# Norms of the first two layers in halves of four tiles, the keys' weights loaded first, and unit-matrix products in TensorE's waits

## The chip, the cores and the metric

The kernel runs on one core of a Trainium2 chip. The metric is device time in microseconds (us) of one execution, and the median over runs is compared. TensorE multiplies matrices, VectorE (DVE in the profile), ScalarE (ACT) and GpSimd (POOL) do the elementwise work, and SyncE (SP) issues nearly all DMA transfers. All five run their own instruction lists and wait for each other on semaphores.

## The reference, cut to what matters

Four layers work on `x`, 2 sequences of 1024 tokens, 128 features each. Every layer is

```python
xn = layernorm(x)                 # mean and variance over the 128 features
s  = attention_L(xn)              # 8 to 16 heads of 64, causal in layers 0, 1, 3
g  = silu(ffn_L(xn))
x  = x + s * g
```

Layers 0, 1 and 3 have softmax attention with 16 heads (layer 0 with rotary position coding and 4 key heads, layer 3 with one key head), layer 2 has an attention among features. The feed-forward parts: layer 0 and layer 3 send each token to 2 of 8 experts with a capacity, layer 1 has 8 small gated experts and a shared one computed densely, layer 2 has three chained ternary products.

## The kernel before, in words

Tokens lie in 16 tiles of 128. One list, built by hand in `whole_order`, holds the steps of the whole program (`od.items`); each engine's program walks that list and does its own part of every step, so the list's order is the order on every engine. `Order.add` also hands out the eight PSUM banks from pools in the order of the list. Products that must be nearly exact split both factors into a rounded part and a rest (`wsp` for weights: ScalarE copies the rounded part, VectorE subtracts; `xT` for the normed tokens) and need three matmuls, `mm3`.

A layer begins with the norm of tiles 0 to 7: `ln1` (VectorE: `bn_stats`, L1895, `bn_aggr`, L1898, and the variance plus epsilon, L1900), `lnr` (ScalarE: logarithm and exponential), `ln2` (VectorE: a Newton step in four small instructions and one more, then half of the normed tiles; ScalarE the other half, L1269), and `xT` for two groups of four tiles (TensorE transposes, L868, ScalarE copies, VectorE subtracts). Tiles 8 to 15 follow later inside the attention (`late_norm`). Then come the first head pair's keys `k`, queries `q` and values `v`, twice (two chunks `c` of 512 tokens). In layer 0 each `k` and `q` needs on VectorE `rts` (L1937), the product with the cosine (L1941) and their sum (`radd`, L1948), then ScalarE's rounded part (`khi`, `qhi`) and VectorE's rest (`klo`, `qlo`), and copies by DMA (`kA`, `qA`). The row maxima (`max`, VectorE L1984 and L1995) follow, and then the loop over 16 pairs (`STEPS`). The three attentions end in `close`, `div` and `out`; `out` adds two head pairs, four matmuls for each, and the second four wait for VectorE's `z`. A `barrier` stops all engines, and the feed-forward part begins: in layers 0 and 3 `cols` (tokens of one expert transposed), `up` and `down`; in layer 1 `f1g`, `f1u`, `f1w`, `f1d`; in layer 2 `f2g`, `f2h`, `f2d`. After layer 0's experts and another barrier, `get` loads the results, and `comb`, `sil`, `xup` make the new `x`, of which layer 1's norm is taken.

The first loads stand on SyncE's queue in this order: tokens 0 and 1 (`xld`), unit matrix, mask and indices (`const`), four pieces of the queries' weights, tokens 2 and 3, the keys' and values' weights, six constants of the attention (`ald`: cosine, sine, biases, output weights) and the router's constants. VectorE's first step is `const`, which waits for three of them. `k` and `q` of layer 0 wait for all six loads of `ald`.

Of the kernel before, what the change touches and what calls it, by code (L numbers as in the profile page):

```python
# [24 lines left out]

PIECES = {0: (("Wq", 0, 512, "wq"), ("Wq", 512, 512, "wq"), ("Wq_rot", 0, 512, "rq"), ("Wq_rot", 512, 512, "rq"),
# [35 lines left out]
class Own:  # L62
# [9 lines left out]
    def settle(self):  # L72
# [322 lines left out]

def norm_order(L, h):
    return [("ln1", L, h), ("lnr", L, h), ("ln2", L, h)] + [("xT", L, g) for g in (2 * h, 2 * h + 1)]
# [78 lines left out]
def whole_order():  # L476
    od = Order()
    od.extend([("xld", 0), ("xld", 1), ("const",)] + [("wld", 0, i) for i in range(4)] + [("xld", 2), ("xld", 3)])
    od.extend([("wld", 0, i) for i in range(4, 7)] + [("ald", 0), ("rtld", 0)])
    od.extend(norm_order(0, 0))  # L480
    od.extend([("wsp", 0, i) for i in range(len(PIECES[0]))])
    attention_order(od, 0, behind_first(), late_norm(0))
    od.extend([("early", 0, 0), ("early", 0, 1)] + [("xrows", 0, u) for u in range(2)] + [("barrier", 0)])
    expert_order(od, 0)
    od.add("barrier", 1)
    od.extend([("get", 0, g) for g in range(4)])
    od.extend(update_order(0, (0, 1)) + norm_order(1, 0))
    rows = update_order(0, (2, 3))
    attention_order(od, 1, router_order(1), [[("rtld", 1)], rows[4:5], rows[5:6]] + late_norm(1), [rows[0:1], rows[1:2], [], rows[2:4]])
    od.extend([("early", 1, 0), ("early", 1, 1), ("barrier", 2)])  # L490
    first_ffn_order(od)
    layer2_order(od)
    od.extend([("k", 3, 0, 0, 0), ("q", 3, 0, 0, 0), ("barrier", 4)])
    attention_order(od, 3, router_order(3), [[("ald", 3)], [("rtld", 3)]] + late_norm(3) + [[("sn", 3, 1)], [], [("snt", 3, 1)]])
    od.extend([("early", 3, 0), ("early", 3, 1)] + [("xrows", 3, u) for u in range(3)] + [("barrier", 5)])
    expert_order(od, 3)
    od.extend([("get", 3, g) for g in range(4)])
    for g in range(5):
        od.extend([("comb", 3, g)] if g < 4 else [])
        od.extend([("sil", 3, g - 1), ("xup", 3, g - 1), ("st", g - 1)] if g else [])  # L500
    return od
# [184 lines left out]
def signals(nc, ctx):  # L686

    s = Box()
# [27 lines left out]

    s.x_in, s.const_in, s.rt_in, s.a_in, s.w_raw = some("x_in", 4), one("const_in"), one("rt_in"), one("a_in"), some("w_raw", 7)
    s.zx, s.zy = {0: one("zx0"), 3: one("zx3")}, {0: one("zy0"), 3: one("zy3")}
# [9 lines left out]
class Plan:  # L728


    def __init__(self, od, s):
        self.od, self.s = od, s
        self.chunks = [(L, b, p, c) for L in ATT for b in range(2) for p in range(8) for c in range(2)]
        self.first = {L: min(i for i, ch in enumerate(self.chunks) if ch[0] == L) for L in ATT}
        self.turned = [it for it in od.items if it[0] in ("q", "k") and it[1] == 0]
        self.tiles = {L: [it for it in od.items if it[0] == "score" and it[1] == L] for L in ATT}
        self.parts = {it: i for L in ATT for i, it in enumerate(self.tiles[L])}
        self.heads, used = {}, [0] * 4
        self.key_items = [it[1:] for it in od.items if it[0] == "khi"]
        for it in od.items:  # L740
            if it[0] == "k" and it[4] == 0:
                L, b, kp = it[1:4]
                for h in [2 * kp, 2 * kp + 1] if L != 3 else [0]:
                    slot = b if L == 3 else h % 4
                    self.heads[L, b, h] = slot, used[slot]
                    used[slot] += 1
        self.adds, n = {}, 0
# [88 lines left out]
def tensor_program(nc, m, s, pl):  # L836
    od, P = pl.od, nc.tensor
# [5 lines left out]
    def mm3(out, lh, ll, rh, rl, start, stop):  # L843
        mm(out, lh.bitcast(FR), rh.bitcast(FR), start, False)
        mm(out, ll.bitcast(FR), rh.bitcast(FR), False, False)
        return mm(out, lh.bitcast(FR), rl.bitcast(FR), False, stop)

    def run(eng):
        phase = 0
        for item in od.items:  # L850
# [6 lines left out]
            if item in od.bank:  # L857
                b, uses, _ = od.bank[item][0]
                ps = m.bank[b]
            L = k[0] if k else None  # L860
            if kind == "xT":
                L, g = k
                w.wait_ge(s.const, 1)
                w.wait_ge(s.xn_v, 4 * od.nth("ln2", L, g // 2))
                w.wait_ge(s.xn_a, 4 * od.nth("ln2", L, g // 2))
                w.wait_ge(s.free[b], uses)
# [105 lines left out]
            elif kind == "close":  # L972
                L, bb, p, c = k
                a = m.A[L]
                w.wait_ge(s.acc, pl.adds[k + (4 * c + 3,)])
                w.wait_ge(s.free[b], uses)
# [3 lines left out]
            elif kind == "out":  # L980
# [136 lines left out]
            elif kind == "a2g":  # L1117
                bb, = k
                w.wait_ge(s.xn_v, 4 * od.nth("ln2", 2, bb))
                w.wait_ge(s.xn_a, 4 * od.nth("ln2", 2, bb))  # L1120
                w.wait_ge(s.free[b], uses)
# [110 lines left out]
def scalar_program(nc, m, s, pl):  # L1232
# [4 lines left out]
    def run(eng):  # L1237
        phase = 0
        for item in od.items:
# [17 lines left out]
            elif kind in ("lnr", "aln1"):  # L1257
                lo, h = 8 * k[-1], 8 * k[-1] + 8
                if k not in ((0, 1), (1, 1), (3, 1)):
                    S.preload_act_table_set("natural_log_exp_and_others")  # L1260
# [4 lines left out]
            elif kind == "ln2":  # L1265
                L, h = k
                w.wait_ge(s.shift, od.nth(*item))
                for n in range(8 * h + 1, 8 * h + 8, 2):
                    S.activation(m.xf[:, n, :], m.x[:, n, :], AF.Identity, bias=m.vc[:, n:n + 1], scale=m.vb[:, n:n + 1]).then_inc(s.xn_a, 1)  # L1269
# [285 lines left out]
def gpsimd_program(nc, m, s, pl, d, xgd, yd):  # L1555
# [4 lines left out]
    def run(eng):  # L1560
        phase = 0
        for item in od.items:
# [62 lines left out]
            elif kind == "resid":  # L1625
                g = k[0]
                sl = slice(4 * g, 4 * g + 4)
                w.wait_ge(s.xn_v, 4 * od.nth("ln2", 2, g // 2))
                w.wait_ge(s.xn_a, 4 * od.nth("ln2", 2, g // 2))
                w.wait_ge(s.a2_bias, g // 2 + 1)  # L1630
# [18 lines left out]
def sync_program(nc, m, s, pl, d, out, xgd, yd, nd):  # L1649
# [11 lines left out]
    def run(eng):  # L1661
        phase = 0
        for item in od.items:
# [5 lines left out]
            elif kind == "xld":  # L1669
                g = k[0]  # L1670
                Y.dma_start(m.x[:, 4 * g:4 * g + 4, :], xv[:, 4 * g:4 * g + 4, :]).then_inc(s.x_in[g], 16)
            elif kind == "const":
                Y.dma_start(m.ident[:], d["c_ident"]).then_inc(s.const_in, 16)
                Y.dma_start(m.maskQ[:, 384:512], d["c_maskQ"]).then_inc(s.const_in, 16)
# [169 lines left out]
def vector_program(nc, m, s, pl):  # L1844
# [16 lines left out]
    def run(eng):  # L1861
        phase = 0
        for item in od.items:
# [9 lines left out]
            if kind == "const":  # L1873
                w.wait_ge(s.const_in, 48)
                V.memset(m.maskQ[:, 0:384], 0.0)
# [8 lines left out]
            elif kind in ("ln1", "aln1"):  # L1884
                lo, h = 8 * k[-1], 8 * k[-1] + 8
                src, eps = m.x, 1e-6 if kind == "aln1" else 1e-5
                if kind == "ln1":
                    if k[0] == 0:
                        w.wait_ge(s.x_in[2 * k[1]], 16)
                        w.wait_ge(s.x_in[2 * k[1] + 1], 16)  # L1890
                    else:
                        w.wait_ge(s.xup, od.nth("xup", k[0] - 1, 2 * k[1] + 1))
                if kind == "ln1":
# [7 lines left out]
            elif kind == "ln2":  # L1901
                L, hf = k
                lo, h = 8 * hf, 8 * hf + 8
                w.wait_ge(s.root, od.step["ln1", L, hf])
                newton(lo, h)
# [612 lines left out]
```

## Time and profile before

| what | value |
|---|---|
| median of 3 runs | 2054.17 us (2050.78 to 2054.45) |
| profiled execution | 2061.33 us, its span 2059.5 us |
| mean granted clock of TensorE | 0.961 of full speed |
| TensorE busy | 1879.4 us, 91% of the span |
| VectorE, GpSimd, ScalarE busy | 67%, 60%, 47% |

Busy time of TensorE says how much of the span it had a matmul in hand, not how fast it went: at a granted clock of 0.50 (1.2 GHz instead of 2.4 GHz) the same matmul is busy for nearly twice the time. A time in brackets in a row of the trace is the idle time of the engine ahead of the instruction, with what ended it.

### The profile page before, as it was taken

To read this page: it belongs to the slowest core of one execution; us is meant where nothing else is said; L and a number is where in the kernel's file an instruction comes from. 1 tells how busy PE (TensorE), PEld (TensorE's weight loads), DVE (VectorE), ACT (ScalarE), POOL (GpSimd) and SP (SyncE) were. 2 spreads that over 40 slices of the span, in tenths; PEclk is the share of its full clock that TensorE was granted. 3 is DMA by queue.
4 is the path that set the end of the run, shared out by engine and by line. 5 is a ranking of instruction groups with operands and counts; after the bars stand their busy time and mean duration, and the time that the engine had idled before them with its cause. 6 is when DMAs were issued, how large, how long until landed. Compare 5 with 4: busy or idle time off the path is not lost.

```text
span 2059.5 us, 31304 instructions
## 1 busy us (share of the span) xinstructions
PE 1879.4 (91%) x9714; PEld 1241.4 (60%) x9714; DVE 1383.7 (67%) x3813; ACT 965.7 (47%) x2004; POOL 1232.9 (60%) x1600
## 2 busy tenths in 40 slices
PE   4899999999995899999999989998889999888985
PEld 3555556656594566666666567887556665445554
DVE  7787778777443676666667556456678888776733
ACT  2435444454454555555554534555344544444443
POOL 1668976767735267677678710011357777788743
PEclk9999999999997899999999989999899999999998
DMA  5335222131162434434434220000322322222233
GB/s 145 88 93 146 56 71 50 44 83 39 31 195 67 99 73 112 98 78 108 98 83 103 64 85 21 1 12 4 89 54 56 73 62 63 72 64 75 55 108 102
DMA packets 125966, 155.54 MB, mean 76 GB/s; under 512 B 21880, under 2 KB 66200, under 8 KB 125544
## 3 DMA queue, kind: packets, MB, share of 16 engines
q1 hardware_dynamic: 121704, 145.42, 28.5%
q0 software_dynamic: 4096, 8.12, 1.2%
q8 instruction: 78, 1.28, 0.2%
q14 instruction: 88, 0.72, 0.1%
HBM read 47.84 MB, written 17.40 MB: 32 GB/s over the span
## 4 chain that ended last, share of the span: by engine, by line
PE 60%; POOL 12%; DVE 12%; issue 10%; ACT 4%; DMA 1%; POOLq 0%; SPq 0%; DVEq 0%; ACTq 0%
PE P L841 59%; POOL acc L1604 5%; POOL yd L1621 3%; DVE P L1995 2%; POOL xg L1612 2%; POOL pr L1582 2%; POOL acc L1601 1%; ACT pr L1363 1%; DVE mx L1984 1%; DVE mx L2005 1%; PE P L926 1%; DMA xg<-xs,sidx 1%; DVE qB L1956 1%; PE P L868 1%; DVE bst L1895 0%
## 5 line engine op out<-in xcount | busy, mean ns | idle before, releaser
L1604 POOL TENSOR_TENSOR acc<-acc,pr 128x512 f32<-128x512 f32 (+3 forms) x768 | 678.1, 906 | 61.5 <-ACT pr L1363 37.1
L1363 ACT ACTIVATE pr<-P 128x512 f32<-128x512 f32 (+1 forms) x768 | 396.2, 567 | 312.2 <-PE P L841 306.6
L841 PE MATMUL P<-pr,vt 128*64 128x512 f32 (+3 forms) x2304 | 433.4, 501 | 17.9 <-POOL pr L1582 17.8
L841 PE MATMUL P<-qA,kA 128*128 128x512 f32 (+2 forms) x1024 | 395.7, 390 | 28.6 <-ACT pr L1363 23.1
L1582 POOL TENSOR_SCALAR_AFFINE_SELECT pr<-pr 128x256 f32<-128x256 f32 x384 | 157.9, 411 | 360.4 <-ACT pr L1363 257.0
L841 PE MATMUL P<-qB,kB 128*128 128x512 f32 (+2 forms) x1024 | 367.9, 365 | 0.0
L841 PE MATMUL P<-kA,qA 128*128 128x512 f32 (+2 forms) x1152 | 312.1, 373 | 18.0 <-DVE rd L2043 4.3
L841 PEld LDWEIGHTS P<-qA,kA 128*128 128x128 f32 x1024 | 194.4, 190 | 154.1 <-issue 73.4
L1984 DVE TENSOR_REDUCE mx<-P 128x1 f32<-128x512 f32 x384 | 244.7, 684 | 53.5 <-PE P L841 51.8
L841 PEld LDWEIGHTS P<-pr,vt 128*64 128x64 f32 x2304 | 142.4, 138 | 222.6 <-issue 150.2
L841 PEld LDWEIGHTS P<-kA,qA 128*128 128x128 f32 x1152 | 193.5, 195 | 124.3 <-issue 67.1
L1995 DVE CUSTOM_DVE_ANT_0 P<-P,maskQ 128x128 f32<-128x128 f32 (+3 forms) x384 | 178.0, 520 | 106.3 <-PE P L841 102.5
L1601 POOL TENSOR_TENSOR acc<-pr,pr 128x384 f32<-128x384 f32 x192 | 218.6, 1150 | 35.4 <-ACT pr L1363 35.2
L841 PEld LDWEIGHTS P<-qB,kB 128*128 128x128 f32 x1024 | 194.9, 190 | 20.9
L1995 DVE CUSTOM_DVE_ANT_0 P<-P,maskQ,mx 128x128 f32<-128x128 f32 (+3 forms) x384 | 188.7, 554 | 12.0 <-PE P L841 9.5
L1358 ACT ACTIVATE pr<-P 128x512 f32<-128x512 f32 x192 | 86.3, 489 | 135.6 <-PE P L841 128.3
L2042 DVE SCALAR_TENSOR_TENSOR P<-P,rd 128x512 f32<-128x512 f32 x96 | 66.6, 693 | 81.5 <-ACT rd L1376 81.5
L841 PE MATMUL P<-xh,weights 128*128 128x512 f32 (+2 forms) x336 | 112.7, 417 | 4.5 <-DVE mx L1995 1.9
L1621 POOL DMA_INDIRECT yd<-y,ni x64 | 62.5, 976 | 84.5 <-DVE y L2273 69.5
L841 PE MATMUL P<-acc,ones 128*64 128x512 f32 x384 | 103.6, 617 | 8.9 <-POOL acc L1604 5.3
L1995 DVE DVE_READ_ACCUMULATOR2_ANT mx<- 128x1 f32 x768 | 108.3, 141 | 0.0
L841 PE MATMUL P<-wo,z 128*128 128x128 f32 x768 | 96.4, 279 | 8.1 <-DVE z L2049 8.1
(348 smaller groups left out, 2695.7 us busy)
## 6 DMA issues: line engine op xcount, KB each, us to landing
qA<-hq SPq DMA_DIRECT2D x384, 128.0 KB
kA<-stage SPq DMA_DIRECT2D x158, 128.0 KB
qB<-qB SPq DMA_DIRECT2D x96, 128.0 KB, 2.4
kB<-stage SPq DMA_DIRECT2D x79, 128.0 KB, 2.4
nr<-null_share SPq DMA_DIRECT2D x64, 128.0 KB
yd<-in_c_zero SPq DMA_DIRECT2D x32, 128.0 KB, 2.8
w<-in_L_W SPq DMA_DIRECT2D x16, 256.0 KB, 6.0
xg<-xg SPq DMA_DIRECT2D x24, 129.0 KB
```

What stands on the lines that cost most here:

```text
L841: return P.matmul(out, lhs, rhs, start=start, stop=stop)
L868: t = P.transpose(ps[:, j * 128:j * 128 + 128], m.xf[:, 4 * g + j, :], m.ident[:])
L1358: S.activation(a.pr[slot][:, :, 512 - wide:512], src, AF.Exp, scale=0.125).then_inc(s.free[b], 1)
L1363: S.activation(a.pr[slot][:, r, 512 - wide:512], m.bank[b][:, 512 - wide:512], AF.Exp, scale=0.125).then_inc(s.free[b], 1)
L1582: G.affine_select(tile, tile, [[0, 2], [1, 128]], ALU.is_ge, 0.0, 0, -1).then_inc(s.sel, 1)
L1601: G.tensor_tensor(acc[:, sl], p0[:, sl], pt[:, sl], ALU.add).then_inc(s.acc, 1)
L1604: G.tensor_tensor(acc[:, sl], acc[:, sl], pt[:, sl], ALU.add).then_inc(s.acc, 1)
L1612: G.indirect_dma_start(xgd[L], bass.IndirectOffsetOnAxis(ap=r.sidx[:, i // 2, i % 2:i % 2 + 1], axis=0), r.xs[i % 2][:], None).then_inc(s. ...
L1621: G.indirect_dma_start(yd[L], bass.IndirectOffsetOnAxis(ap=e.ni[u % 4][0:wide, t:t + 1], axis=0), e.y[u % 4][0:wide, t, :], None).then_inc ...
L1984: V.reduce_max(mx[:, 8 + j:9 + j], ps[:, 0:wide], X).then_inc(s.free[b], 1)
L1995: top = V.tensor_tensor_reduce(tile, tile, m.maskQ[:, 512 - wide:512], 1.0, least, ALU.add, ALU.max, mx[:, j:j + 1])
L2042: chain(V.scalar_tensor_tensor(out=m.bank[b][:], in0=m.bank[b][:], scalar=-1.0, in1=y[:], op0=ALU.mult, op1=ALU.mult))
```

## The change

- The norm's steps can take four tiles at a time (`norm_tiles`, `norm_items`). Layer 0's and layer 1's first eight tiles are normed as two such halves; the other layers and the late halves stay at eight.
- Layer 0: the keys' weights and their turned twin are loaded first, then the first halves of the queries' weights, then `ald`, the other weights, mask and indices, tokens 2 and 3. The unit matrix has its own semaphore. Weight pieces are split where they are needed; the last two behind the second chunk's values. `const` on VectorE moves behind the first chunk's values. The first `k` and its sum stand ahead of the second group's `xT`.
- Layer 1: the update of token group 0 comes first, its norm's statistics begin ahead of group 1's update, and `k` and `q` of the first chunk stand ahead of the second group's `xT`.
- `idle(n, item)` has TensorE multiply the unit matrix with itself n times (128x128, f32) into the bank that `item` will fill, ahead of the waits of ten steps (`IDLE`) and between the two halves of the last `out` of each of the three attentions (`IDLE_OUT`). The product is overwritten. Ahead of `xT` of layer 1 the idle products wait for `comb` of group 1.

```diff
-PIECES = {0: (("Wq", 0, 512, "wq"), ("Wq", 512, 512, "wq"), ("Wq_rot", 0, 512, "rq"), ("Wq_rot", 512, 512, "rq"),
-              ("Wk", 0, 256, "wk"), ("Wk_rot", 0, 256, "rk"), ("Wv", 0, 256, "wv")),
+PIECES = {0: (("Wk", 0, 256, "wk"), ("Wk_rot", 0, 256, "rk"), ("Wq", 0, 512, "wq"), ("Wq_rot", 0, 512, "rq"),
+              ("Wv", 0, 256, "wv"), ("Wq", 512, 512, "wq"), ("Wq_rot", 512, 512, "rq")),
...
+IDLE = {("max", 1, 0, 0, 0, 0, 0, 0): 3, ("max", 3, 0, 0, 0, 0, 0, 0): 3, ("f1g", 0, 0): 7,
+        ("f2h", 0, 0, 0): 7, ("f2h", 1, 3, 0): 8, ("cols", 0, 0): 3, ("cols", 3, 0): 3, ("up", 0, 0, 0): 5,
+        ("up", 3, 0, 0): 3, ("xT", 1, 0): 10}
+IDLE_OUT = {0: (7, ("up", 0, 0, 0)), 1: (7, ("f1g", 0, 0)), 3: (9, ("up", 3, 0, 0))}
...
+def norm_tiles(kind, *k):
+    if kind == "aln1":
+        return 8 * k[0], 8 * k[0] + 8
+    L, h, *c = k
+    return (8 * h + 4 * c[0], 8 * h + 4 * c[0] + 4) if c else (8 * h, 8 * h + 8)
+def norm_items(L, h, c):
+    return [(kind, L, h, c) for kind in ("ln1", "lnr", "ln2")]
...
+    def idle(n, item):
+        b, uses, _ = od.bank[item][0]
+        w.wait_ge(s.free[b], uses)
+        for _ in range(n):
+            mm(m.bank[b][:, 0:128], m.ident[:], m.ident[:], True, True)
...
+            if item in IDLE:
+                if kind == "xT":
+                    w.wait_ge(s.const, 1)
+                    w.wait_ge(s.comb, od.nth("comb", 0, 1))
+                idle(IDLE[item], item)
...
                 for chunk, pair in both:
+                    if pair == p and k[1:] == (1, 7, 1):
+                        idle(*IDLE_OUT[L])
                     w.wait_ge(*pl.weighed(*chunk))
...
-    od.extend([("xld", 0), ("xld", 1), ("const",)] + [("wld", 0, i) for i in range(4)] + [("xld", 2), ("xld", 3)])
-    od.extend([("wld", 0, i) for i in range(4, 7)] + [("ald", 0), ("rtld", 0)])
-    od.extend(norm_order(0, 0))
-    od.extend([("wsp", 0, i) for i in range(len(PIECES[0]))])
-    attention_order(od, 0, behind_first(), late_norm(0))
+    od.extend([("xld", 0), ("idld",), ("xld", 1)] + [("wld", 0, i) for i in range(4)] + [("ald", 0)])
+    od.extend([("wld", 0, i) for i in range(4, 7)] + [("cld",), ("xld", 2), ("xld", 3), ("rtld", 0)])
+    od.extend(norm_items(0, 0, 0) + [("ln1", 0, 0, 1), ("wsp", 0, 0), ("wsp", 0, 1), ("xT", 0, 0), ("lnr", 0, 0, 1), ("ln2", 0, 0, 1)])
+    od.extend([("wsp", 0, 2), ("wsp", 0, 3), ("k", 0, 0, 0, 0), ("radd", 0, "k", 0, 0, 0), ("xT", 0, 1), ("khi", 0, 0, 0, 0),
+               ("klo", 0, 0, 0, 0), ("wsp", 0, 4)])
+    attention_order(od, 0, behind_first(), late_norm(0), [[("const",)], [], [("wsp", 0, 5)], [("wsp", 0, 6)]])
...
-    od.extend(update_order(0, (0, 1)) + norm_order(1, 0))
+    od.extend(update_order(0, (0,)) + [("comb", 0, 1)] + norm_items(1, 0, 0)[:1] + [("sil", 0, 1), ("xup", 0, 1)])
+    od.extend(norm_items(1, 0, 0)[1:] + [("ln1", 1, 0, 1), ("xT", 1, 0)] + norm_items(1, 0, 1)[1:])
+    od.extend([("k", 1, 0, 0, 0), ("khi", 1, 0, 0, 0), ("klo", 1, 0, 0, 0), ("q", 1, 0, 0, 0), ("xT", 1, 1)])
```

## Rows read from the trace of the kernel before

**Rows 1.** The page, part 4: engines' shares of the chain that ended last.

```profile
PE 60%; POOL 12%; DVE 12%; issue 10%; ACT 4%; DMA 1%; POOLq 0%; SPq 0%; DVEq 0%; ACTq 0%
```

**Rows 2.** Windows: stretch, length, busy time by engine, TensorE's granted clock (PEclk), DMA.

```profile
566.00:576.00 10.00, 7.25 (x28) 6.49 (x27) 3.99 (x15) 5.89 (x11) 0.00 (x0) 0.50 0.74 211
...
1194.00:1204.00 10.00, 7.68 (x22) 5.90 (x23) 2.84 (x6) 3.17 (x8) 0.53 (x1) 0.50 0.56 172
...
1416.00:1419.00 3.00, 2.66 (x6) 2.15 (x7) 2.20 (x4) 1.91 (x2) 0.00 (x0) 0.50 0.00 0
1447.00:1456.50 9.50, 9.50 (x29) 6.65 (x29) 7.31 (x23) 1.63 (x6) 0.00 (x0) 0.50 0.39 89
1986.00:1996.00 10.00, 6.78 (x25) 5.59 (x26) 4.12 (x16) 4.24 (x8) 0.00 (x0) 0.50 0.42 121
577.00:640.00 63.00, 62.64 (x506) 62.10 (x505) 26.78 (x105) 35.50 (x82) 33.94 (x35) 1.00 0.45 136
```

**Rows 3.** The chain, first 40 us: start, length, what.

```profile
5.87 1.51 DVE bst L1895 x8
...
8.08 1.23 DVE va L1900
...
12.62 1.96 PE P L868 x8
...
24.82 0.74 DVE rts L1937
...
29.04 0.66 DVE rts L1937
...
36.99 0.13 DVE P L1995
```

**Rows 4.** DMA issues of the first 80 us: the tokens; last column us to landing.

```profile
x<-in_x SPq DMA_DIRECT2D x4, 256.0 KB, 4.4
```

**Rows 5.** Timeline: matmuls behind the waits that get idle products, [idle before <-releaser].

```profile
565.14 1.27 PE L841 MATMUL P<-wo,z 128*128 128x128 f32 x8 [2.45 <-DVE z L2049]
...
570.49 0.66 PE L841 MATMUL P<-xth,w1h 128*128 128x384 f32 x1 [1.91 <-DVE w1l L2239]
...
1193.91 1.94 PE L841 MATMUL P<-wo,z 128*128 128x128 f32 x8 [2.45 <-DVE z L2049]
...
1198.17 0.76 PE L841 MATMUL P<-xh,gh 128*128 128x512 f32 x1 [2.32 <-DVE gl L2302]
...
1282.31 7.30 PE L841 MATMUL P<-hs,hw 128*128 128x512 f32 x24 [2.35 <-issue]
...
1416.34 4.43 PE L841 MATMUL P<-hs,hw 128*128 128x512 f32 x12 [2.98 <-DVE hs L2351]
...
1445.15 0.74 PE L841 MATMUL P<-kA,qA 128*128 128x256 f32 x4 [1.25 <-DMA qA<-hq]
...
1987.09 2.07 PE L841 MATMUL P<-wo,z 128*128 128x128 f32 x8 [3.19 <-DVE z L2049]
...
1993.16 0.60 PE L841 MATMUL P<-xth,w1h 128*128 128x308 f32 x1 [1.30 <-DVE w1l L2239]
```

**Rows 6.** Timeline, 577 us: f32 matmuls of 128x128, one behind the other.

```profile
577.05 2.84 PE L841 MATMUL P<-w,h 128*128 128x128 f32 x24
```

**Rows 7.** Timeline: layer 1's start, from `comb` to the first maxima.

```profile
658.08 1.14 DVE L2282 SCALAR_TENSOR_TENSOR xf<-xl,wk,xf 128x128 f32<-128x128 f32 x4 [1.51 <-DMA xl<-yd]
...
667.76 1.94 PE L868 MATMUL P<-ident,xf 128*128 128x128 f32 x8 [23.27 <-ACT xf L1269]
...
675.05 2.53 SPq L1724 DMA_DIRECT2D qA<-hq  x4
...
679.90 0.36 PE L841 MATMUL P<-kA,qA 128*128 128x256 f32 x1 [1.51 <-DVE z L1965]
```

**Rows 8.** Timeline: ScalarE's work behind layer 1's barrier and in layer 2's norm.

```profile
1202.46 0.62 ACT L1470 CAST selr<-sel 8x512 fp32r<-8x512 f32 x1 [2.25 <-DMA sel<-in_c_sel]
...
1287.38 1.65 ACT L1269 ACTIVATE xf<-x,vc,vb 128x128 f32<-128x128 f32 x4 [0.60 <-DVE vc L1906]
```

More of the change, by code:

```diff
@@ L715, in signals @@
     s.pool, s.kqz, s.radd, s.sel, s.acc, s.ab0, s.resid = one("pool_step"), one("kqz"), one("radd"), one("sel"), one("acc"), one("ab0"), one("resid")
-    s.x_in, s.const_in, s.rt_in, s.a_in, s.w_raw = some("x_in", 4), one("const_in"), one("rt_in"), one("a_in"), some("w_raw", 7)
+    s.id_in, s.x_in, s.const_in, s.rt_in, s.a_in, s.w_raw = one("id_in"), some("x_in", 4), one("const_in"), one("rt_in"), one("a_in"), some("w_raw", 7)
     s.zx, s.zy = {0: one("zx0"), 3: one("zx3")}, {0: one("zy0"), 3: one("zy3")}
@@ L746, in __init__ @@
                     used[slot] += 1
+        self.normed, n = {}, 0
+        for it in od.items:
+            if it[0] == "ln2":
+                lo, hi = norm_tiles(*it)
+                n += (hi - lo) // 2
+                self.normed |= {(it[1], g): n for g in range(lo // 4, hi // 4)}
         self.adds, n = {}, 0
@@ L860, in run @@
             L = k[0] if k else None
+            if item in IDLE:
[3 more added lines that the diff above has]
+                idle(IDLE[item], item)
             if kind == "xT":
                 L, g = k
-                w.wait_ge(s.const, 1)
-                w.wait_ge(s.xn_v, 4 * od.nth("ln2", L, g // 2))
-                w.wait_ge(s.xn_a, 4 * od.nth("ln2", L, g // 2))
+                w.wait_ge(s.id_in, 16)
+                w.wait_ge(s.xn_v, pl.normed[L, g])
+                w.wait_ge(s.xn_a, pl.normed[L, g])
                 w.wait_ge(s.free[b], uses)
@@ L974, in run @@
                 a = m.A[L]
+                w.wait_ge(s.const, 1)
                 w.wait_ge(s.acc, pl.adds[k + (4 * c + 3,)])
@@ L1118, in run @@
                 bb, = k
-                w.wait_ge(s.xn_v, 4 * od.nth("ln2", 2, bb))
-                w.wait_ge(s.xn_a, 4 * od.nth("ln2", 2, bb))
+                w.wait_ge(s.xn_v, pl.normed[2, 2 * bb])
+                w.wait_ge(s.xn_a, pl.normed[2, 2 * bb])
                 w.wait_ge(s.free[b], uses)
@@ L1257, in run @@
             elif kind in ("lnr", "aln1"):
-                lo, h = 8 * k[-1], 8 * k[-1] + 8
-                if k not in ((0, 1), (1, 1), (3, 1)):
+                lo, h = norm_tiles(*item)
+                if k not in ((0, 1), (1, 1), (3, 1), (0, 0, 1), (1, 0, 1)):
                     S.preload_act_table_set("natural_log_exp_and_others")
@@ L1265, in run @@
             elif kind == "ln2":
-                L, h = k
+                lo, hi = norm_tiles(*item)
                 w.wait_ge(s.shift, od.nth(*item))
-                for n in range(8 * h + 1, 8 * h + 8, 2):
+                for n in range(lo + 1, hi, 2):
                     S.activation(m.xf[:, n, :], m.x[:, n, :], AF.Identity, bias=m.vc[:, n:n + 1], scale=m.vb[:, n:n + 1]).then_inc(s.xn_a, 1)
@@ L1627, in run @@
                 sl = slice(4 * g, 4 * g + 4)
-                w.wait_ge(s.xn_v, 4 * od.nth("ln2", 2, g // 2))
-                w.wait_ge(s.xn_a, 4 * od.nth("ln2", 2, g // 2))
+                w.wait_ge(s.xn_v, pl.normed[2, g])
+                w.wait_ge(s.xn_a, pl.normed[2, g])
                 w.wait_ge(s.a2_bias, g // 2 + 1)
@@ L1671, in run @@
                 Y.dma_start(m.x[:, 4 * g:4 * g + 4, :], xv[:, 4 * g:4 * g + 4, :]).then_inc(s.x_in[g], 16)
-            elif kind == "const":
-                Y.dma_start(m.ident[:], d["c_ident"]).then_inc(s.const_in, 16)
+            elif kind == "idld":
+                Y.dma_start(m.ident[:], d["c_ident"]).then_inc(s.id_in, 16)
+            elif kind == "cld":
                 Y.dma_start(m.maskQ[:, 384:512], d["c_maskQ"]).then_inc(s.const_in, 16)
@@ L1873, in run @@
             if kind == "const":
-                w.wait_ge(s.const_in, 48)
+                w.wait_ge(s.const_in, 32)
                 V.memset(m.maskQ[:, 0:384], 0.0)
@@ L1901, in run @@
             elif kind == "ln2":
-                L, hf = k
-                lo, h = 8 * hf, 8 * hf + 8
-                w.wait_ge(s.root, od.step["ln1", L, hf])
+                lo, h = norm_tiles(*item)
+                w.wait_ge(s.root, od.step[("ln1",) + k])
                 newton(lo, h)
```

10 lines of the change are left out of this document (4 added, 6 removed).

## The prediction

> **What bounds the kernel now.** I read the chain that ended last first, then the windows for TensorE's clock, then the timeline at each place that the change touches. The chain runs through TensorE for 60% of the span and through VectorE for 12% [rows 1]. In the long loops TensorE never rests: in layer 0's experts it is busy 62.64 of 63 us, at full clock (2.4 GHz) [rows 2]. So a stage that begins earlier moves all that follows. The change touches the exceptions. At the start the chain lies on VectorE, link by link, until the first maxima at 36.99 [rows 3]. At the seams between stages TensorE waits 1.25 to 3.19 us for other engines [rows 5], and then works at the lower clock (1.2 GHz, 0.50) for up to 10 us: 566 to 576, 1194 to 1204, 1986 to 1996 [rows 2].
>
> **Price of an idle product.** An f32 matmul shows as two records: four matmuls of `out` are eight of them [rows 5]. Back to back at full clock 24 records take 2.84 us [rows 6], so one idle product costs 0.24 us. At the lower clock eight records take 1.94 us [rows 5], 0.48 us a product at most. 3, 5, 7, 8, 9 and 10 products cost 0.7, 1.2, 1.7, 1.9, 2.1 and 2.4 us, or twice that.
>
> **Layer 0's start.** Today the statistics begin at 5.87, and 2.21 us later, for eight tiles, the variance's step begins, which takes 1.23 [rows 3]. From then (9.31) to the transposes it is 3.3 us, of which ScalarE's four tiles are 4 x 0.41 [rows 3, 8]. New, with the first tokens landed at 4.2 (an estimate: pieces need 4.4 us in the median with others ahead of them [rows 4]; 3.7 to 5.2 possible): 1.1 for four tiles' statistics and 1.2 for the step give 6.5, then 3.3 less two tiles (0.8) give 9.0. Four transposes (half of 1.96 [rows 3]), a copy of 0.62 [rows 8] and a subtraction of at most 0.74 (any pass over 512 columns, as `rts` [rows 3]) give 11.4: there the first `k` can start on TensorE. The second half's norm runs meanwhile: from ScalarE's copy (10.6) the same 2.5 to 13.1, then the roundings of two query pieces on ScalarE, 2 x 0.62, and the last subtraction, 15.1. `k`'s six matmuls are hidden behind that. VectorE's work on one `k` or `q`, with ScalarE's share, takes 24.82 to 29.04 less the values' 0.74, so 3.5 us [rows 3]. `k`: 18.6; a small split: 19.0; `q` and values (4.2): 23.2; the two memsets of `const`, which now stand here, 0.5 (an estimate, less than one such pass): 23.7. The second chunk's `rts` thus moves from 29.04 to 23.7, by 5.3. From there to the maxima it is 7.95 us as before, plus the last two weight splits, 2 x 0.74: 33.1 instead of 36.99. Gain 3.8. If the variance's step, a few elements wide, takes next to nothing instead of 1.23, up to 1.2 more; with the tokens a microsecond later, 1.0 less: 2.5 to 5.0. What is moved past on SyncE's queue (mask, indices, tokens 2 and 3) is needed by the maxima and the late norm, 10 us later or more. What is late next is VectorE again, whose list is full up to the maxima.
>
> **Layer 1's start.** `comb` of group 1 ends at 659.22, the transposes begin at 667.76 [rows 7]. Of these 8.5 us, statistics of four tiles (1.1), two tiles on ScalarE (0.8) and two passes of group 1's update (1.4, now done while ScalarE loads its table and takes the roots) leave the path; `comb` of group 1, now behind group 0's update, comes 0.6 later. So the transposes begin at about 664.7, 3.0 earlier, and `k` waits for four, not eight, of them, 1.0 less. Against that, `k`'s copy stands behind the second half's norm on ScalarE, which gives back about 0.9. The queries' copies to `qA`, on which the first maxima wait, so leave at about 672 instead of 675.05 and the maxima start 3.1 earlier than 679.90 [rows 7]. The ten idle products begin at 659.8 and, at the lower clock, end at 664.2 to 664.6: just covered; without the cover they cost what they overrun. They should have the clock up for `k`, `q` and the values. I count 0.4 for that in the maxima's phase (0 to 2.0: VectorE is the other limit there). Together 3.5.
>
> **The seams.** Three `out`: 7, 7 and 9 products (1.7, 1.7, 2.1) lie inside waits of 2.45, 2.45 and 3.19 [rows 5]. Their second halves take 1.27, 1.94 and 2.07 today and about 1.0 at full clock: 0.25, 0.95 and 1.05 gained, on the path, as VectorE's last sum and the barrier wait for them.
> Layer 0's experts: three products ahead of `cols` (0.7) are covered as ScalarE must first load a table and round a weight; five ahead of `up` (1.2) lie in a wait of 1.91 [rows 5]. From 570.49 to 576 `up` runs at half clock [rows 2, 5]; full clock would save 2.75; I take 2.0, as ScalarE and the first weights must keep up. The tail behind the experts shifts with them.
> Layer 3's experts, likewise: 1993.16 to 1996, half of 2.85 is 1.4, idle products inside 1.30 [rows 2, 5].
> Layer 1's feed-forward: seven products (1.7) in what the barrier leaves of 2.32, about 1.5 [rows 5]: 0.15 lost. 1198.17 to 1204 could save 2.9, but ScalarE waits for a load until 1202.46 [rows 8] and empties no bank before. I take 0.5 (0 to 1.5). With `out`: 1.3.
> Layer 2: seven products in 2.35 ahead of the first `f2h` [rows 5]; but the second group's transposes wait for ScalarE's normed tiles until 1289.03 [rows 8], so of some 1.6 us only 0.3 stays. Eight products in 2.98 ahead of the last chunk's [rows 5], where 2.9 us at half clock follow (1416.3 to 1419.2) and TensorE alone is the limit: 1.4.
> Layer 3's maxima: three products (0.7) in 1.25 [rows 5]. The clock was at 0.50 from 1447 to 1456.5 [rows 2]; VectorE, busy 7.3 of these 9.5, is near its own limit: 0.5 (0 to 2.0).
>
> A row speaks against all this: at 1445.15 TensorE had waited only 1.25 us, and from 1447 on it was at the lower clock all the same [rows 2, 5]. The Trainium skill (TensorE: Matmul & The Clock Gate, Part 1, "A second HAM failure mode") says that short idles between groups of matmuls can be enough to make the clock swing. By that rule filled waits that still leave some 0.3 to 1.1 us empty may fall too, and the sum would be that of the second rival instead of the one below; the trace agrees with it at 1447.
>
> **Sum.** 3.8 + 3.5 + (0.25 + 2.0) + 1.3 + 0.3 + 1.4 + 0.5 + (1.05 + 1.4) = 15.5. The profiled execution, 2061.3, becomes 2045.8; its distance to the median of the runs, 7.1, is left as it is: 2054.2 - 15.5 = 2038.7 us.
>
> **Rivals.**
> First, the constants come late. `k` of layer 0 waits for six loads (`ald`), which now stand behind 1.3 MB of tokens and weights (512, 64, 256 and 512 KB by their shapes); no row shows when they land, only that at 24.82 they were there. If they land around 18 and not by 15.1, the start's gain shrinks to about 0.9: 2041.6.
> Second, the clock falls anyway. Then only the orders gain, 3.8 + 3.1, and idle products run at 0.48: ahead of `cols` and `up`, 1.5 and 1.3 us more than the waits hold; ahead of `f1g`, 1.4. 6.9 - 4.2 = 2.7: 2051.5. For: 1447. Against: 577 to 640 and the f32 records in it at 1.00 [rows 2, 6].
> Third, slower: the idle products stand on the path. 75 of them at 0.24 are 17.9 us; TensorE works its list in order, and whatever of them is left when the awaited data come delays it. Were all on the path, 2054.2 - 6.9 + 17.9 = 2065.2. The point from which it decides is 11 of the 17.9 uncovered. Against: the waits they stand in add up to more [rows 5, 7].
>
> **Chances.** Forecast 0.64, first rival 0.19, second 0.12, third 0.05. The best ends of all terms (5.0, 5.1, 3.0, 2.5, 0.5, 1.5, 2.0, 2.5) add up to 22.1: 2032.1. Range 2030.5 to 2050; outside it lie the third rival and most of the second. 0.2% is 4.1 us, about what a measurement of this kernel can tell from no change; the second rival stays within it in the main. Faster 0.87, same 0.08, slower 0.05.
>
> **What would show it.** In the profile after: the first maxima near 33 and 4 us less up to layer 0's loop; layer 1's first maxima about 3 us sooner after `comb`; eight records of the last `out` in about 1.1 us each time; granted clock 1.00 where rows 2 has 0.50, save perhaps in the maxima's phases. Wrong it would be if `rts` of the first `k` waits for a load, if the clock falls between the idle products and the work, or if a matmul behind them starts later than what it waits for.

## The result, and the profile after

The change made the kernel faster, but by half of what was forecast: 2047.95 us in the median of 8 runs (2045.77 to 2053.33) against 2054.96 us of the kernel before (8 runs), a ratio of 0.9963 [0.9953, 0.9972], where 2038.7 had been said. A second set of 11 runs gave 0.9968 [0.9959, 0.9978]. That is 6.6 to 7.6 us instead of 15.5. TensorE's mean granted clock rose from 0.963 (11 runs of the kernel before) to 0.973.

The profiled execution took 2048.59 us, its span is 2046.9 us: 12.6 us under the profiled span of before. First the start. The chain, to be read against [rows 3]:

```profile
3.67 0.88 DVE bst L1936 x4
...
4.99 0.30 DVE va L1941
...
6.18 3.16 DVE vc L1899
...
10.77 1.10 PE P L905 x4
...
16.82 0.66 DVE rts L1977
...
25.53 0.60 DVE rts L1977
...
34.69 0.21 DVE P L2035
```

The tokens landed at 3.67 instead of 4.2 and the step on the variance took 0.30 us instead of 1.2, both better than forecast. Then one step of the Newton iteration on 128x4 numbers took 3.16 us, where its neighbours take 0.16. From there all went as forecast, some 1.7 us late: the first `rts` stood at 16.82 instead of 15.1, that of the second chunk at 25.53 instead of 23.7. The first maxima came 2.4 us sooner than before (VectorE's timeline has them at 34.61), not 3.8.

The seams, timeline, against [rows 5]:

```profile
561.52 1.16 PE L867 MATMUL P<-wo,z 128*128 128x128 f32 x8 [0.89 <-DVE z L2089]
...
566.80 0.41 PE L867 MATMUL P<-xth,w1h 128*128 128x384 f32 x1 [0.69 <-DVE xtl L2285]
...
1180.62 1.16 PE L867 MATMUL P<-wo,z 128*128 128x128 f32 x8 [0.89 <-DVE z L2089]
...
1184.18 0.48 PE L867 MATMUL P<-xh,gh 128*128 128x512 f32 x1
...
1267.31 2.06 PE L867 MATMUL P<-hs,hw 128*128 128x512 f32 x8 [0.84 <-DVE hs L2385]
...
1401.46 0.73 PE L867 MATMUL P<-hs,hw 128*128 128x512 f32 x2 [1.54 <-DVE hs L2391]
...
1971.74 1.16 PE L867 MATMUL P<-wo,z 128*128 128x128 f32 x8 [1.18 <-DVE z L2089]
...
1976.93 0.38 PE L867 MATMUL P<-xth,w1h 128*128 128x308 f32 x1 [0.43 <-DVE xtl L2285]
...
1981.95 0.63 PE L867 MATMUL P<-xth,w1h 128*128 128x308 f32 x1 [2.67 <-DVE w1l L2279]
```

The second half of every `out` takes 1.16 us; about 1.1 had been said. Where a bracket stands, the idle products ended before what they stood ahead of, and 0.43 to 1.54 us of waiting are left; ahead of `f1g`, of layer 1's first transposes and of the two first maxima nothing is left. The last row is new: TensorE waits 2.67 us for the second unit (the next block of tokens) of layer 3's experts. The windows, against [rows 2]; layer 0's experts end earlier now, at 636.98, so theirs is moved with them:

```profile
562.00:572.00 10.00, 8.47 (x67) 8.09 (x66) 5.01 (x21) 6.91 (x14) 0.00 (x0) 1.00 0.70 202
...
573.30:636.30 63.00, 61.23 (x494) 60.59 (x494) 27.09 (x105) 35.88 (x81) 36.38 (x37) 1.00 0.45 138
...
1181.00:1191.00 10.00, 7.72 (x41) 5.70 (x41) 4.57 (x9) 4.73 (x10) 0.53 (x1) 1.00 0.68 217
...
1401.00:1404.00 3.00, 2.54 (x11) 2.12 (x12) 2.20 (x4) 1.92 (x2) 0.00 (x0) 1.00 0.02 5
...
1424.00:1433.00 9.00, 8.84 (x36) 7.45 (x36) 4.12 (x17) 1.54 (x4) 2.37 (x3) 0.62 0.87 194
...
1972.00:1980.00 8.00, 6.03 (x41) 4.93 (x40) 2.19 (x7) 3.51 (x7) 0.00 (x0) 1.00 0.41 113
1981.00:1988.00 7.00, 6.05 (x26) 6.05 (x27) 2.52 (x12) 3.17 (x7) 0.00 (x0) 0.52 1.06 310
```

At the seams the clock is at 1.00 where it was at 0.50, until the wait at 1981.95; behind it TensorE works at 0.52. Around layer 3's first maxima (1428.87) it is low as before, 0.62 on the mean from 1424 to 1433. And in layer 0's experts TensorE, busy for 62.64 of 63 us before, is busy for 61.23 now.

Where the 12.6 us came from, read as the lead of one instruction over its twin of before: 2.4 us at the first maxima, 3.6 at layer 0's last `out`, 12.1 at layer 1's first maxima (667.82 against 679.90 [rows 7]), 14.0 at `f1g`, 16.3 at layer 3's first maxima and 16.3 at the end of layer 3's last `out`. So there this pair of profiles lay 16.3 us apart, more than the forecast's 15.5. At the last `w,h` (the matmuls of `down`) 12.2 are left: layer 3's experts took back 4.1. The chain shows how:

```profile
1974.09 1.77 SPq L1837
1975.91 3.61 DMA b<-in_L_b
1981.95 7.59 PE P L867 x36
1990.32 0.72 issue
1991.04 0.78 POOL yd L1661
```

SyncE's issue of the second small load behind the barrier took 1.77 us (0.43 in the kernel before), the third load landed 3.61 us behind its own issue, ScalarE and VectorE waited for it, the clock fell, and 36 matmuls took 7.59 us. From 1991 on the chain runs over GpSimd's scatters, one behind the other, which nothing on TensorE shortens.

### The profile page after: what moved, and what is told of

Same layout as the page of the kernel before. It is cut to its first block, busy times and chain, and to the rows that moved or that the text cites. A ratio compares the mean times of both kernels' runs of the same rounds, so it can differ in the third digit from the quotient of the medians.

```text
span 2046.9 us, 31623 instructions
## 1 busy us (share of the span) xinstructions
PE 1884.8 (92%) x9864; PEld 1249.3 (61%) x9864; DVE 1387.3 (68%) x3825; ACT 965.0 (47%) x2008; POOL 1232.5 (60%) x1600
## 4 chain that ended last, share of the span: by engine, by line
PE 58%; POOL 12%; DVE 12%; issue 10%; ACT 4%; DMA 2%; SPq 1%; POOLq 0%; DVEq 0%; ACTq 0%
PE P L867 57%; POOL acc L1644 5%; POOL yd L1661 3%; DVE P L2035 2%; POOL pr L1622 2%; POOL xg L1652 1%; POOL acc L1641 1%; ACT pr L1403 1%; DVE mx L2024 1%; DVE mx L2045 1%; DMA qA<-hq 1%; PE P L963 1%; DVE qB L1996 1%; DMA xg<-xs,sidx 0%; DVE bst L1936 0%
```

## Experiments

**The kernel before once more, and the two halves of the change alone.** The kernels: unchanged; with `IDLE = {}` and no idle product in `out`; and the old orders with `idle`, `IDLE` and `IDLE_OUT` put in.

```diff
-IDLE = {("max", 1, 0, 0, 0, 0, 0, 0): 3, ...}
+IDLE = {}
...
-                    if pair == p and k[1:] == (1, 7, 1):
-                        idle(*IDLE_OUT[L])
```

> The kernel before, unchanged, for a second profile and more times. Theory A (the profiled execution that the forecast's terms were read from was unusual: 6.4 us above the median of eight runs, and the excess lay in the stretches that the terms price): this profile's span is 2051 to 2056, the mean granted clock is above 0.961, and at some of the seams priced in the forecast the waits or the low clock are smaller than in rows 2, 3, 5 and 7. Theory B (that execution is like all others, and the gain is eaten behind layer 2): the span is 2057 to 2061 again with the same seams.

> The changed kernel without any idle product: the two new orders alone. By the trace of the changed kernel the orders gave 2.4 us at the start and about 3.1 at layer 1's start, 5.5 together: ratio to before 0.9973 (theory A: the idle products then add 1 to 2 us in a usual execution). If the idle products are worth what the two traces show beside the orders, 10.6 us less 3.7 given back (theory B), they make up all of the 7.0 us between the medians, and the orders alone stand near 1.000.

> The kernel before with the idle products alone, in its old orders. Theory A: 1 to 2 us faster, ratio 0.9990 to 0.9995, for most of what the traces show was the unusual execution. Theory B: 5 to 7 us faster, ratio 0.9966 to 0.9976. In its trace the clock should stay at 1.00 from 566 to 576 and at 0.50 nowhere behind the last out of layers 0 and 3.

Before again: 2056.11 us, ratio 1.0001 [0.9990, 1.0011], span of the profile 2056.9, clock 0.962: between both theories. The seams show the same waits and falls of the clock, but a wait of 2.40 us ahead of the last `w,h` of layer 0 is 0.79 here and in all 18 later profiles. So 1.6 of the 6.4 us by which the first profile lay above the median were its own. The whole stage, from layer 0's last `out` to its last `w,h`, took 78.1 us in it and 74.2 to 75.9 in the six other profiles without idle products there; the rest is not found. Orders only: 0.9970 [0.9958, 0.9981], 6.2 us, at a clock of 0.964. Idle products only: 0.9988 [0.9979, 0.9997], 2.5 us, at 0.970. The clock rose by 0.7 points, and 8.6 us had been forecast for it: theory A.

The traces of the orders alone show one reason. The windows of layer 2's two seams, first in the kernel before (second profile), then with the orders alone:

```profile
1278.00:1281.50 3.50, 3.50 (x10) 2.71 (x9) 3.33 (x19) 0.89 (x4) 0.00 (x0) 0.51 0.00 0
1411.00:1414.50 3.50, 2.89 (x7) 2.31 (x8) 2.54 (x4) 1.91 (x2) 0.00 (x0) 0.53 0.00 0
```

```profile
1267.00:1277.00 10.00, 8.54 (x39) 6.86 (x40) 8.24 (x38) 6.59 (x13) 0.00 (x0) 1.00 0.01 2
1401.00:1405.00 4.00, 3.91 (x19) 3.25 (x20) 2.02 (x4) 2.73 (x4) 0.00 (x0) 1.00 0.00 0
```

The first `f2h` waits 2.36 us with the orders alone, 2.35 in the kernel before: the clock fell in the one and not in the other. Of the seven profiles without idle products in layer 2 the clock fell in six at the first `f2h`, and in four at the last chunk's, where the wait was 3.0 to 3.3 us in these four and 1.3 to 1.7 in the three others. How long the wait is, and whether it costs the clock, differs from one profile to the next; the forecast took both as certain.

**Layer 3's experts.** Three idle products ahead of `cols` and three ahead of `up` left out; the whole change once more.

```diff
-        ... ("cols", 3, 0): 3, ("up", 0, 0, 0): 5, ("up", 3, 0, 0): 3, ("xT", 1, 0): 10}
+        ... ("up", 0, 0, 0): 5, ("xT", 1, 0): 10}
```

> The changed kernel without the six idle products ahead of layer 3's experts (cols 3, up 3); those ahead of its last out stay. In the changed kernel's trace the first up of layer 3's experts ran at full clock, was done 1.3 us sooner, and then TensorE waited 2.67 us behind loads, fell to the lower clock and gave back 3.7 us. If that belongs to the idle products, this kernel is 1 to 3 us faster than the whole change (ratio to before 0.995 to 0.9955). If the lateness of the loads was an accident of one execution, it is 0 to 1.4 us slower (ratio 0.9965 to 0.997).

> The whole change once more, for a second profile and for a time on the same chip as the three kernels below. In the first profile of the changed kernel, layer 3's first up took until 8.26 us later to be followed by the first w,h, against 5.6 to 6.3 in the five other traces, as TensorE waited 2.67 us for the second token block's columns, behind the landing of b and place. If that is a consequence of the idle products ahead of it, it comes again (over 7.5 us, and the last stage 38 us or more); if it was an accident of one execution, 5.2 to 6.3.

Without them: 0.9952 [0.9938, 0.9965], 9.9 us, and the stage takes 46.6 us from the end of the last `out` to the last `w,h`. The whole change again: 0.9968, with 8.44 us from the first `up` to the first `w,h` and 50.7 for the stage. The intervals of the times overlap, but the stage is clear: 49.0 to 50.7 us in all five profiles with these products, the new orders and the loads at their old place, 46.5 to 47.6 in the eight without these products. So it is no accident of one execution; it belongs to the idle products, in the new orders. What goes with it, the transfers tell: behind the barrier (1973 to 1976) one packet of instructions is fetched.

```profile
q8 instruction: 1, 0.02, 2.6%
```

In the kernel without the six products none is fetched there, and SyncE's issue takes its usual time, first that kernel, then the whole change:

```profile
1976.37 0.43 SPq L1837 DMA_DIRECT2D place<-in_c_place  x1
```

```profile
1974.09 1.77 SPq L1837 DMA_DIRECT2D place<-in_c_place  x1
```

The kernel with the idle products in the old orders fetches none there either, and its stage takes 46.7 us: no loss, and no gain. The Trainium skill (Runtime: NRT & Kernel Launch, "Instruction fetch mechanics") has the fetch come in blocks of 16 KiB, 256 instructions, mostly hidden; the packet's size agrees (0.02 MB), and here it was not hidden from the loads. Over all 20 profiles the two go together: in eleven such a packet is fetched within 2 us of the end of this `out`, and one of SyncE's next issues takes 1.4 to 1.9 us; in the nine others there is no packet there, and these issues take 0.3 to 0.5. That the packet holds up the issue is read from this coincidence; it was not tried by itself.

Then the two smallest loads were put ahead of the barrier, and only `down` waits for the third (512 KB):

```diff
+    flat = m.bst[:].rearrange("p n k -> p (n k)")
+    m.b13, m.place3 = flat[:, 0:32], flat[:, 32:56]
...
                 Y.dma_start(m.stage[i][:, 0:src.shape[1]], src).then_inc(s.early[i], 16)
+                if k == (3, 1):
+                    Y.dma_start(m.b13[:], d["L3_b1"]).then_inc(s.e_pre, 16)
+                    Y.dma_start(m.place3[:], d["c_place3"]).then_inc(s.e_pre, 16)
...
-                w.wait_ge(s.e_in, 48 * (1 if L == 0 else 2))
+                w.wait_ge(*((s.e_in, 48) if L == 0 else (s.e_pre, 32)))
...
```

> The changed kernel with two small loads of layer 3's experts (b, place) issued ahead of the last barrier into memory that is free by then. If these two hold up ScalarE's first activations and VectorE's row numbers (landing 5.8 us behind the barrier), the second up starts 1.5 to 2.5 us sooner, TensorE's clock stays at 1.00 in that stage and the kernel is 2 to 3 us faster than the whole change. Rival (the expert weights behind them on SyncE's queue are as late): the wait only moves to the third token block's weights, 0 to 0.8 us faster.

> The whole change with the early loads of layer 3's experts alone, once more. If this mend alone is worth what its stage shows (from the first up to the last w,h 42.3 us instead of 46.5, less 1.0 by which up began later): 3.4 us under the whole change, ratio 0.9950. If the first five runs were typical: 0.9962. If only both mends together help, the same 0.9962 with the stage at 42 to 43 all the same.

0.9962 [0.9949, 0.9975], then 0.9955 [0.9940, 0.9969]; the stage took 47.3 and 45.0 us instead of 50.6. The second one's window and chain:

```profile
1979.00:1990.00 11.00, 10.57 (x75) 9.20 (x74) 6.15 (x29) 7.49 (x18) 0.12 (x1) 1.00 1.00 301
```

```profile
1981.34 1.93 PE P L869 x12
1983.26 0.41 PE P L1102 x3
1983.67 4.71 PE P L869 x36
...
1989.88 0.78 POOL yd L1663
```

TensorE is busy for 10.57 of 11 us, and the same 36 matmuls take 4.71 instead of 7.59 us, at full clock. In the first one's profile they took 4.70, but something else went wrong:

```profile
1978.42 1.65 PE L869 MATMUL P<-ident 128*128 128x128 f32 x6
1979.72 0.61 PE L869 MATMUL P<-xth,w1h 128*128 128x308 f32 x1
```

The clock was at 0.66 from 1974 to 1980, three idle products took 1.65 us instead of 0.94, and the first `up` stands straight behind them, 1.0 us later than in the second profile. Of the six profiles with idle products here and early loads two are like this (47.3 us for the stage) and four like the second (45.0). So the wait and the loss behind it were the loads' and went with them. In the times of the runs, 0.2 to 2.7 us under the whole change, the gain can't be told from none.

**The 3.16 us at the start.** In both kernels GpSimd writes a row of ones, at the same time:

```profile
5.77 3.50 POOL L1573 MEMSET kB<- 1x4096 f32 x1
```

This is the kernel before; the memset ends at 9.27, and the variance's step that took 1.22 us there ended at 9.30. In the changed kernel the memset ends at 9.29, the step at 9.33. The memset was put behind the second half's norm:

```diff
                 own.settle()
+                if k[0] == 0:
+                    w.wait_ge(s.xn_v, pl.normed[0, 1])
                 G.memset(a.kB[0:1], 1.0).then_inc(s.kqz, 1)
```

> The changed kernel with one memset of GpSimd (a row of ones, 1 x 4096, 3.50 us, in the traces from 5.79 to 9.29) put behind the norm of the second four tiles. Theory port: VectorE's TENSOR_SCALAR at 6.18, which took 3.15 us and ended at 9.33, stood still because GpSimd held what it needs; with the memset away it takes 0.2 and the first maxima start 2.5 to 3 us sooner than 34.61, at 31.6 to 32.1; ratio to before 1.2 to 1.5 thousandths lower than the whole change. Rival (weights or instructions arrive no sooner): the step still ends at about 9.3, or the saved time reappears as a wait for a load, and the maxima start at 34 or later.

> The whole change with the late memset alone, once more. If the 2.4 us by which the first maxima come sooner reach the end: ratio 0.9955. If the first six runs were typical and layer 0's loop swallows them: 0.9968. In the trace TENSOR_SCALAR takes 0.2 us and the maxima start near 32.3 either way.

0.9968 [0.9956, 0.9979], then 0.9949 [0.9934, 0.9964]. Timeline of VectorE, then two links of the chain, of the first run:

```profile
6.18 0.17 DVE L1901 TENSOR_SCALAR vc<-vc 128x4 f32<-128x4 f32 x1
...
32.27 0.29 DVE L2037 CUSTOM_DVE_ANT_0 P<-P,maskQ 128x128 f32<-128x128 f32 x1
```

```profile
7.33 6.94 DMA wo<-in_L_Wo
14.29 0.75 DVE rts L1979
```

The step takes 0.17 us, the maxima start at 32.27, 4.7 us sooner than in the kernel before. So GpSimd held VectorE up. In the times of the runs the 2.3 us won here show in the second set only. The Trainium skill (SBUF — State Buffer, "Who interferes with whom") says why: a `tensor_scalar` can use two ports of SBUF, one of which it shares with GpSimd, and whichever comes second stands still until the other's instruction ends; the trace agrees to 0.04 us. Next in line is the last of `ald`'s loads, landed at 14.27: the wait of the first rival, 0.45 us of it.

**A ring of eight instead of four tiles of row numbers** in the experts, first alone, then with both mends, twice; then both mends without the ring.

```diff
-        e.ni = [sb(stack, f"ni{i}", [128, 3], U32) for i in range(4)]
+        e.ni = [sb(stack, f"ni{i}", [128, 3], U32) for i in range(8)]
...
-                if u >= 4:
-                    w.wait_ge(s.y_out[u % 4], y_count(L, u - 4))
+                if u >= 8:
+                    w.wait_ge(s.y_out[u % 4], y_count(L, u - 8))
```

> The whole change with the ring of eight row-number tiles in the experts alone. If VectorE's standstill for a scatter's landing is what takes back the time that up gains at full clock in layer 0, the stretch from layer 0's last out to its last w,h is about 73.3 us (74.3 and 75.1 in the two traces of the whole change) and the kernel is 1 us faster, ratio 0.9962. Rival (TensorE is held up by something else by then): 74 to 75 us and no gain.

> ones_late and e3_pre together, and a ring of eight instead of four row-number tiles for the experts' scatters. Theory given back: in layer 0's experts TensorE's waits for xtl of 0.62 and 0.36 us around 595 and 604 are there because VectorE's list stood still 5.7 us for a scatter's landing; with eight tiles they are gone and the stage from its first up to its last w,h is 1.0 us shorter. With the other two, 5 to 6.5 us faster than the whole change, ratio to before 0.9932 to 0.994. Rival (each wait is replaced by the next load or scatter): 2 us or less.

> The whole change with the late memset, the early loads and the ring of eight, once more. The first six runs gave 0.9929, 6 us better than the whole change, though the stage times of their profile explain only 2 to 4. If the stage times are right: 0.9945 to 0.9955. If the runs are: 0.9925 to 0.9935.

> The whole change with the late memset and the early loads, without the ring of eight. With the ring: 0.9925 and 0.9929. If the scatters are the place where the time is taken back, 1 to 1.5 us behind that by the stage times: 0.9932 to 0.9936. If the ring is what sets the other gains free: 0.9955 or more, as each mend alone gave (0.9957 to 0.9968).

The ring alone: 0.9957 [0.9940, 0.9974]. With both mends 0.9929 [0.9916, 0.9943] and 0.9925 [0.9910, 0.9940]; both mends without it 0.9926 [0.9913, 0.9939]. By the times of the runs the ring can't be told from none. What it was aimed at is there all the same, VectorE's and TensorE's rows in layer 0's experts of the changed kernel:

```profile
593.27 0.23 DVE L2293 SCALAR_TENSOR_TENSOR nf<-xg,place 128x2 f32<-128x2 f32 x2 [5.73 <-DMA yd<-y,ni]
```

```profile
595.54 0.38 PE L867 MATMUL P<-xth,w1h 128*128 128x256 f32 x1 [0.62 <-DVE xtl L2285]
```

VectorE stands still for a scatter's landing, and TensorE loses part of what it had won. The ring does end that: from layer 0's first `up` to its last `w,h` TensorE waits 1.2 to 3.7 us in the nine profiles with idle products there and four tiles, and 0.8 to 1.1 in the four with eight; the stage takes 75.2 us on the mean in the nine and 73.3 in the four; 73.3 had been expected. The whole change with both mends is 15 us faster than the kernel before, the best of all versions: 2040.79 and 2042.83 us with the ring, 2043.27 without.

**Idle products seam by seam, in the mended kernel** (with the ring); first none, then one layer's alone, with `IDLE` and `IDLE_OUT` cut accordingly.

> The two new orders, the late memset, the early loads and the ring of eight, but no idle product. Theory A (idle products do raise the clock and, where no load or scatter takes it back, gain 2 to 4 us): this kernel stands 2 to 4 us behind the one with them, ratio 0.9940 to 0.9952, and its mean granted clock is near 0.964 against 0.973. Rival (a raised clock buys nothing): the same time as with them, 0.9929, at that lower clock.

> Both orders, the late memset, the early loads, the ring of eight, and idle products at layer 0's seam alone (out 7, cols 3, up 5). Without any idle product this kernel took 2048.35 us (0.9961), with all 2040.79 (0.9925). If the forecast's terms hold in the mended kernel: 2.25 us of the 7.5, ratio 0.9950. By the stage times (73.8 against 74.9 us from layer 0's last out to its last w,h, and 0.25 in that out): 1.3 us, 0.9955. If the 7.5 us come from one other stage: 0.9961.

> As the last, but idle products alone at the seams of layers 1 and 2 and ahead of the first maxima of layer 3 (xT 10, max 3, out 7, f1g 7, f2h 7 and 8, max 3). If the forecast's terms hold: 0.4 + 1.3 + 0.3 + 1.4 + 0.5 = 3.9 us, ratio 0.9942. By the traces the clock stays up at layer 2's seams in some executions without them too: then 1 to 2 us, 0.9951 to 0.9956.

> As the last, but idle products alone at layer 3's last seam (out 9, cols 3, up 3). If the forecast's terms hold: 2.45 us, ratio 0.9949. By the stage times (40.9 to 42.1 us from the first up to the last w,h against 43.1, and 0.9 in that out, less up to 1.2 where an instruction fetch falls behind the barrier): 1 to 3 us, 0.9946 to 0.9956.

None of them: 0.9961 [0.9947, 0.9976], clock 0.964. Layer 0's: 0.9965 [0.9953, 0.9977]. Layers 1 and 2: 0.9959 [0.9946, 0.9972]. Layer 3's: 0.9941 [0.9929, 0.9952]. All: 0.9925 [0.9910, 0.9940]. So the idle products do buy about 7 us once the loads and the memset are out of the way. The largest part seems to lie where the forecast had lost most, in layer 3: 4 us, of which its stage and its `out` show 2.7 in the profiles. With intervals of 2.5 us to either side the smaller terms can't be told apart by time, and the three parts add up to 4 of the 7 us.

**Layer 1's order alone:** the old order of layer 0 put back into the kernel with the orders only.

> The kernel before with the new order of layer 1's start alone: no idle products, the old order of layer 0's start. By the traces the stretch from layer 0's last w,h to layer 1's first maxima is 38.6 to 39.1 us with the new order and 41.8 to 43.4 with the old. Theory A (both starts keep what they gain): 3.7 us faster, ratio 0.9982, and the start's 2.4 us make up the rest of the 6.2 us of both orders. Rival (the loop behind the start swallows what the start gains): layer 1's order is the whole of it, ratio 0.9970.

0.9991 [0.9980, 1.0002]: 1.9 us, by itself not clear of no change. In its trace layer 1's start takes 39.0 us against 42.6 with the old order, as in theory A; the interval holds theory A's 0.9982 and not the rival's 0.9970.

## Why the prediction was wrong, step by step

What the time of one run can't resolve, the stages of all 20 profiles do, each taken between two landmarks; "maxima" is the first maximum of a whole row, `selr` the first matmul that reads it. Means in us, with the number of profiles:

| stage | without | with | gain | forecast |
|---|---|---|---|---|
| start to layer 0's maxima, 41.48 in the first profile (old, new order) | 41.6 (4) | 39.1 (7) | 2.5 | 3.8 |
| same, memset late | 41.6 (4) | 37.2 (9) | 4.4 | |
| layer 0's last `w,h` to layer 1's maxima (orders) | 42.6 (3) | 38.9 (5) | 3.6 | 3.1 |
| same (idle products on top) | 38.9 (5) | 38.8 (12) | 0.1 | 0.4 |
| layer 0: last `out` to last `w,h` (idle, four tiles) | 76.0 (4) | 75.2 (9) | 0.8 | 2.0 |
| same, ring of eight | 74.9 (3) | 73.3 (4) | 1.6 | |
| layer 1: last `out` to `selr` (idle) | 8.3 (7) | 8.0 (13) | 0.3 | 0.35 |
| layer 2: first to last `f2h` (idle) | 147.3 (7) | 146.1 (13) | 1.2 | 1.7 |
| layer 2's last `f2h` to layer 3's maxima (idle) | 23.1 (7) | 22.8 (13) | 0.3 | 0.5 |
| layer 3: last `out` to last `w,h` (idle, new orders) | 46.9 (8) | 49.8 (5) | -2.9 | 1.4 |
| same, loads early | 46.9 (8) | 45.8 (6) | 1.1 | |

The three `out` gain 0.4, 0.6 and 0.5 in the same way (forecast 0.25, 0.95, 1.05). With them the whole change adds up to some 7.5 us; 6.6 to 7.6 were measured. That the two agree so closely is partly luck. The 0.8 of layer 0's experts is 0.1 without the first profile, and the stretches that are not in the table differ from one profile to the next by more than most of these terms: the attention loops by up to 3.6 us, layer 1's feed-forward behind `selr` by up to 4.6, with no sign that follows the change.

- **The step that failed most** is "Layer 3's experts, likewise: ... half of 2.85 is 1.4". Idle products of 0.24 us each and the clock were as said, the first `up` ran at full clock; but what `up` delivers can't be used before the load `b` has landed, 4.6 us behind the barrier in the kernel before too. That had been asked for layer 1 (ScalarE's load at 1202.46 [rows 8]) and not for layer 3. So TensorE reached the same wait earlier, fell to the lower clock behind it, and a late issue made it worse: 4.3 us less than forecast (-2.9 instead of 1.4). With the loads early and the clock up, as in four of six profiles, the stage takes 45.0 us, 1.9 less than without idle products: the term itself was not too high.
- **Layer 0's start** was sized 1.3 us too high. The variance's step of 1.23 us [rows 3] was noted as odd, with up to 1.2 us more to gain, and its cause was not looked for. It was GpSimd's memset. Starting earlier, the chain ran into it for 3 us instead of 1.
- **Layer 0's experts**: 2.0 forecast, 0.8 found. The clock came as said, 1.00 in the first 5 us of `up` in all 13 profiles with idle products ahead of it and 0.50 to 0.69 in the seven without, and up to the first `w,h` 1.6 us were won. Then VectorE's wait for a scatter's landing gave part of it back; with the ring of eight the 1.6 us stay. So "TensorE never rests" [rows 2] was in part the slow `up`'s doing; the chain there runs over GpSimd's scatters in both kernels, which the summed shares of [rows 1] hide.
- **Layer 2**: the mechanism was right and the size is a mean. Without idle products the stage took 147.5 to 149.3 us in the four profiles in which the clock fell at both places and 145.9 to 146.5 in the three others; with them it took 145.8 to 146.3 in all 13.
- **Layer 1's start and the three `out`** came much as said: 3.6 us of the order where 3.1 had been forecast, though the transposes' part was added up wrongly (1.1, 0.8 and 1.4 less 0.6 make 2.7 and not 3.0), and some 1.6 us for the `out` instead of 2.25. The 0.4 for the idle products on top were not found (0.1).
- **Layer 3's maxima**: 0.5 forecast and not found; 0.3 lies within the scatter of that stage (21.2 to 24.6 us). The clock was low in the 4 us ahead of these maxima in all 20 profiles, 0.50 to 0.74, with idle products and without.
- **The median**: the distance of 7.1 us was carried over as it was, so that terms read from an execution slower than most were taken off a usual one. Layer 0's experts were 2.2 us or more slower in it than in the other profiles without idle products there. The sum of stages agrees with the medians, the difference of the two profiles (12.6) does not.
- **The rivals**: constants late: not in the change, where VectorE was later still, and next in line once the memset is gone. Clock falls anyway: not at the filled seams of the profile above, though up to 1.54 us of them stayed empty, but at layer 3's maxima, behind the new wait at 1981, and in part at 1192 to 1197. In other profiles idle products did run at the lower clock, at about the price given: ahead of `f1g` in four of 13, 3.0 to 3.3 us instead of 1.8, and `f1g` began 1.0 to 1.4 us later; ahead of layer 3's `cols` and `up` in two of twelve, as shown. Idle products on the path: 23 of the 75 leave no rest, and the stages they stand in lost nothing by it on the mean (0.1 to 0.3 us gained).

Open is why both mends together gain some 8 us and each alone 0 to 4; their stages explain 5.9. Open too is why the clock holds through a wait in one execution and not in another.

## What to carry to other kernels

Filling a wait keeps the clock up, but the time is won only if the engine behind the wait is what the chain runs over; follow the chain past the seam, to the next load and the next scatter, before a gain is priced. A small instruction that takes ten times its neighbours' time may be a collision with another engine, as here: look at what ends when it ends, as a step moved earlier may run into more of it. One profile of a kernel whose stages swing by 3 us or more is not a base for terms of 1 us.

## What the runs showed of the hardware

A memset of GpSimd over 1x4096 numbers (3.50 us) held back a VectorE `TENSOR_SCALAR` of 128x4 until it ended, for 3.15 us, while `TENSOR_TENSOR` and `bn_stats` beside it ran on. In the changed kernel and its variants a fetch of 16 KB of instructions fell on SyncE's issues behind layer 3's barrier, and one of these took 1.4 to 1.9 us instead of 0.3 to 0.5, in eleven of eleven profiles with such a fetch and in none of the nine without. Unit-matrix products in a wait kept the clock up for the work behind it at layer 0's experts in 13 of 13 profiles (1.00, against 0.50 to 0.69 without).
